# Four graph layers on one core: 98 edge tiles in place of 100, and the second layer's dense bias added by VectorE in PSUM

### What does this kernel compute?

```python
edge_index = jnp.stack([src, dst])
x = _layernorm(x + _L0_gnn_ref(x, src, dst, ...))          # attention, 8 heads, max/exp/sum by dst
x = _layernorm(x + _L1_gnn_ref(x, edge_index, W1, b1, W2, b2))   # two GCN layers, 128 -> 256 -> 128
x = _layernorm(x + _L2_gnn_ref(x, edge_index, W, a_src, a_dst))  # GAT, 4 heads
x = _layernorm(x + _L3_gnn_ref(x, ..., edge_attr_42, ...))       # two relational layers, 10 relations
...
h = x @ W
msgs = h[src] * norm[:, None]
agg = jax.ops.segment_sum(msgs, dst, num_segments=n_nodes)
return agg + b
```

### What was edited?

The tiles are T = 7 x 14 = 98 in place of 10 x 10 = 100. Loops that took four tiles at once now have a last pass of two (`tiles_in`, `ends_pass`). In the weights of edges a partition holds 7 blocks, and 14 x 8 = 112 partitions are used, in place of 10 blocks on 80 partitions. In the first layers' dense part the tile x1b and GpSimd's addition are gone; VectorE adds b2c to p_h2 in place, after ScalarE's copy, and then adds p_h2 and x1. x1 has 5 buffers in place of 3, and they come free by y2.

```diff
-BLOCKS, BLOCK = 10, 10
+BLOCKS, BLOCK = 7, 14
 T = BLOCKS * BLOCK
...
-PASSES = T // UNROLL
+PASSES = (T + UNROLL - 1) // UNROLL
...
+def tiles_in(j):
+
+    return min(UNROLL, T - UNROLL * j)
+
+
+def ends_pass(t):
+    return t % UNROLL == UNROLL - 1 or t == T - 1
...
     def __init__(self, nc, mem, io, W):
+        self.biased = mem.sem("d_h2_biased")
         super().__init__(nc, mem, io, W,
-                         {"xT": 3, "y1": 3, "sq1": 1, "x1": 3, "x1b": 3, "x1T": 2, "g0": 2, "g1": 1, "h2": 2, "y2": 3, "sq2": 1, "x2": 3, "x3": 3},
+                         {"xT": 3, "y1": 3, "sq1": 1, "x1": 5, "x1T": 2, "g0": 2, "g1": 1, "h2": 2, "y2": 3, "sq2": 1, "x2": 3, "x3": 3},
...
         if (g := self.group(s, 29)) is not None:
             self.made(dve, "p_h2", g)
             self.made(dve, "h2", g)
-            self.made(dve, "x1b", g)
+            p = self.P["p_h2"]
+            self.nc.vector.tensor_tensor(p[:, :, :], p[:, :, :], over_tiles(self.W["b2c"]), ALU.add).then_inc(self.biased, 1)
+            self.made(dve, "x1", g)
+            dve.wait_ge(self.biased, g + 1)
             self.left(dve, "y2", "sq2", g)
             self.left(dve, "y2", "x2", g)
             self.left(dve, "y2", "x3", g)
-            self.nc.vector.tensor_tensor(self.buf("y2", g)[:, :, :], self.P["p_h2"][:, :, :], self.buf("x1b", g)[:, :, :], ALU.add).then_inc(self.S["y2"], 1)
+            self.nc.vector.tensor_tensor(self.buf("y2", g)[:, :, :], p[:, :, :], self.buf("x1", g)[:, :, :], ALU.add).then_inc(self.S["y2"], 1)
...
-        if (g := self.group(s, 26)) is not None:
-            self.made(pool, "x1", g)
-            self.left(pool, "x1b", "y2", g)
-            pool.tensor_tensor(self.buf("x1b", g)[:, :, :], self.buf("x1", g)[:, :, :], over_tiles(self.W["b2c"]), ALU.add).then_inc(self.S["x1b"], 1)
         if (g := self.group(s, 16)) is not None:
             self.made(pool, "r1", g)
             self.left(pool, "x1", "p_x1T", g)
-            self.left(pool, "x1", "x1b", g)
+            self.left(pool, "x1", "y2", g)
             self.left_by_store(pool, "x1", g)
...
-        half = BLOCKS // 2
+        half = (BLOCKS + 1) // 2
...
                 for n in range(2):
-                    part = D["scores"][:, n * T // 2:(n + 1) * T // 2, :].rearrange("p t h -> p (t h)")
-                    nc.vector.tensor_tensor(part, part, p_back[n][:, 0:half * P], ALU.subtract).then_inc(s["shifted"], 1)
+                    blocks = range(n * half, min(BLOCKS, (n + 1) * half))
+                    part = D["scores"][:, blocks[0] * BLOCK:(blocks[-1] + 1) * BLOCK, :].rearrange("p t h -> p (t h)")
+                    nc.vector.tensor_tensor(part, part, p_back[n][:, 0:len(blocks) * P], ALU.subtract).then_inc(s["shifted"], 1)
```

More of the change, by code:

```diff
@@ L142, in landed @@
     def landed(self, eng, t):
-        eng.wait_ge(self.sem(t), 16 * (self.stages * (T // GATHERS) + t // GATHERS + 1))
+        eng.wait_ge(self.sem(t), 16 * (self.stages * len(range(t % GATHERS, T, GATHERS)) + t // GATHERS + 1))
     def free(self, eng, t):
@@ L704, in load @@
                     wait(sp, s["multiplied"], j - SOURCES + 1)
-                    sp.dma_start(sources[j % SOURCES][:, :, :].rearrange("p t e -> p (t e)"),
-                                 row_vector(io["src_f"][j * UNROLL * F:(j + 1) * UNROLL * F])).then_inc(s[f"sources_loaded{j % SOURCES}"], 16)
+                    sp.dma_start(sources[j % SOURCES][:, 0:tiles_in(j), :].rearrange("p t e -> p (t e)"),
+                                 row_vector(io["src_f"][j * UNROLL * F:(j * UNROLL + tiles_in(j)) * F])).then_inc(s[f"sources_loaded{j % SOURCES}"], 16)
                 for j in range(3):
@@ L732, in step @@
                         pool.wait_ge(s[f"sources_loaded{k % SOURCES}"], 16 * (k // SOURCES + 1))
-                        part = sources[k % SOURCES][0:T, :, :]
+                        part = sources[k % SOURCES][0:T, 0:tiles_in(k), :]
                         pool.tensor_scalar(part, part, starts[:, 0:1], None, ALU.is_ge).then_inc(s["steps_full"], 1)
@@ L745, in step @@
                         wait(pe, s["hits_full"], j - 1)
-                        for u in range(UNROLL):
+                        for u in range(tiles_in(j)):
                             slots = sources[j % SOURCES][:, u, :]
@@ L773, in step @@
                         wait(dve, s["found_full"], j - 1)
-                        nc.vector.scalar_tensor_tensor(out=hits[j % 2][:, :, :], in0=p_apart[j % 2][:, :, :], scalar=0.0,
-                                                       in1=ordinal[:, :].unsqueeze(1).to_broadcast([F, UNROLL, F]),
+                        n = tiles_in(j)
+                        nc.vector.scalar_tensor_tensor(out=hits[j % 2][:, 0:n, :], in0=p_apart[j % 2][:, 0:n, :], scalar=0.0,
+                                                       in1=ordinal[:, :].unsqueeze(1).to_broadcast([F, n, F]),
                                                        op0=ALU.is_equal, op1=ALU.mult).then_inc(s["hits_full"], 1)
@@ L778, in step @@
                         dve.wait_ge(s["hits_full"], j + 1)
-                        nc.vector.tensor_reduce(found[:, j * UNROLL:(j + 1) * UNROLL], hits[j % 2][:, :, :], AX.X, ALU.max).then_inc(s["found_full"], 1)
+                        nc.vector.tensor_reduce(found[:, j * UNROLL:j * UNROLL + tiles_in(j)], hits[j % 2][:, 0:tiles_in(j), :], AX.X, ALU.max).then_inc(s["found_full"], 1)
                 over_all_tiles(step, places, lambda i: beside.dense.dve(dve, i))
@@ L829, in step @@
                         wait(sp, s["same_full"], j - 1)
-                        sp.dma_start(keys[j % 2][:, :, :].rearrange("p t e -> p (t e)"),
-                                     row_vector(io["dst_f"][k * F:(k + UNROLL) * F])).then_inc(s[f"keys_loaded{j % 2}"], 16)
+                        sp.dma_start(keys[j % 2][:, 0:tiles_in(j), :].rearrange("p t e -> p (t e)"),
+                                     row_vector(io["dst_f"][k * F:(k + tiles_in(j)) * F])).then_inc(s[f"keys_loaded{j % 2}"], 16)
                     if (t := at(k, 3)) is not None and t % UNROLL == 0:
@@ L834, in step @@
                         sp.wait_ge(s["same_full"], j + 1)
-                        sp.dma_start(io["same"][:, t:t + UNROLL, :], same[j % 2][:, :, :]).then_inc(s[f"same_stored{j % 2}"], 16)
+                        sp.dma_start(io["same"][:, t:t + tiles_in(j), :], same[j % 2][:, 0:tiles_in(j), :]).then_inc(s[f"same_stored{j % 2}"], 16)
                 over_all_tiles(step, places, lambda i: beside.dense.sp(sp, i))
@@ L898, in step @@
                         wait(dve, s[f"same_stored{j % 2}"], 16 * (j // 2))
-                        nc.vector.tensor_tensor(same[j % 2][:, :, :], keys[j % 2][:, :, :],
-                                                D["dst_col"][:, t:t + UNROLL].unsqueeze(2).to_broadcast([F, UNROLL, F]), ALU.is_equal).then_inc(s["same_full"], 1)
+                        n = tiles_in(j)
+                        nc.vector.tensor_tensor(same[j % 2][:, 0:n, :], keys[j % 2][:, 0:n, :],
+                                                D["dst_col"][:, t:t + n].unsqueeze(2).to_broadcast([F, n, F]), ALU.is_equal).then_inc(s["same_full"], 1)
                 over_all_tiles(step, places, lambda i: beside.dense.dve(dve, i))
@@ L1065, in clear, with first @@
             pool.memset(m[:, :, :], 0.0).then_inc(self.s["link_cleared"], 1)
+    def first(self, j):
+        return T - UNROLL * j - tiles_in(j) if self.backwards else UNROLL * j
     def load(self, sp, j):
-        n, tiles = j % LOADS, (PASSES - 1 - j if self.backwards else j) * UNROLL
+        n, tiles, count = j % LOADS, self.first(j), tiles_in(j)
         if j < LOADS:
@@ L1071, in load @@
         wait(sp, self.s[self.used], UNROLL * (j - LOADS + 1))
-        sp.dma_start(self.same_[n][:, :, :], self.io["same"][:, tiles:tiles + UNROLL, :]).then_inc(self.s[f"tables_loaded{n}"], 16)
-        sp.dma_start(self.link_[n][self.slot:self.slot + 1, :, :].rearrange("p t e -> p (t e)"),
-                     self.marks[tiles:tiles + UNROLL, :].rearrange("(a t) e -> a (t e)", a=1)).then_inc(self.s[f"tables_loaded{n}"], 16)
+        sp.dma_start(self.same_[n][:, 0:count, :], self.io["same"][:, tiles:tiles + count, :]).then_inc(self.s[f"tables_loaded{n}"], 16)
+        sp.dma_start(self.link_[n][self.slot:self.slot + 1, 0:count, :].rearrange("p t e -> p (t e)"),
+                     self.marks[tiles:tiles + count, :].rearrange("(a t) e -> a (t e)", a=1)).then_inc(self.s[f"tables_loaded{n}"], 16)
     def step(self, sp, k):
@@ L1083, in place @@
     def place(self, t):
-        u = t % UNROLL
-        return (t // UNROLL) % LOADS, UNROLL - 1 - u if self.backwards else u
+        j = t // UNROLL
+        return j % LOADS, (mirrored(t) if self.backwards else t) - self.first(j)
     def ready(self, pe, t):
@@ L1100, in edge_rows @@
 def edge_rows(table, j):
-    return table[N + UNROLL * j * F:N + UNROLL * (j + 1) * F, :].rearrange("(t p) f -> p t f", p=F)
```

(64 more changed lines are left out.)

### Where does the old version spend its time?

The page is one execution under the profiler, slowest core; times in us unless marked ns, Lnnn a source line. Parts: engine busy times, 40 slices in busy tenths (PEclk is TensorE's granted clock), DMA queues, the critical chain, the costliest instruction groups (busy, mean ns, idle before and its releaser), DMA issues. The chain is left out here.

```text
span 2447.9 us, 51153 instructions
## 1 busy us (share of the span) xinstructions
PE 2072.3 (85%) x12429; PEld 1603.0 (65%) x12429; DVE 1931.7 (79%) x6246; ACT 1535.6 (63%) x4995; POOL 1480.0 (60%) x1755
## 2 busy tenths in 40 slices
PE   4999889888867749997777997566769999899995
PEld 3887777777655539996665996456646666555553
DVE  4655999999779977885775776588768888698885
ACT  2777666666668867775665886477734444355553
POOL 2776888888644445554785773222246556478886
PEclk9999999999989979998998998899879999899998
DMA  6676667666544445655785554344343333212221
GB/s 128 233 233 214 226 226 231 225 230 225 195 146 151 144 139 159 191 176 158 240 250 162 182 194 138 117 137 149 121 127 83 87 89 88 70 50 67 64 66 37
DMA packets 291546, 376.19 MB, mean 154 GB/s; under 512 B 59002, under 2 KB 142896, under 8 KB 291258
## 3 DMA queue, kind: packets, MB, share of 16 engines
q1 hardware_dynamic: 253128, 321.34, 41.0%
q0 software_dynamic: 25600, 51.09, 7.7%
q10 hardware_dynamic: 12530, 0.50, 0.4%
HBM read 167.38 MB, written 206.80 MB: 153 GB/s over the span
## 5 line engine op out<-in xcount | busy, mean ns | idle before, releaser
L1985 DVE SCALAR_TENSOR_TENSOR phase_added<-phase_p_w,relation,phase_added 128x128 f32<-128x128 f32 x1200 | 344.8, 343 | 11.2 <-PE phase_p_w L1899 8.5
L1899 PE MATMUL phase_p_w<-w_rel,phase_rowsT 128*128 128x512 f32 (+1 forms) x600 | 260.5, 527 | 0.4 <-ACT phase_rowsT L1951 0.4
L315 PE MATMUL phase_p_h<-W2c,phase_g 128*128 128x128 f32 x1568 | 206.2, 287 | 58.7 <-ACT phase_g L268 44.6
L473 POOL TENSOR_TENSOR phase_o<-phase_y,phase_r 128x512 f32<-128x512 f32 x98 | 106.7, 1089 | 244.0 <-DVE phase_r L279 243.1
L315 PEld LDWEIGHTS phase_p_h<-W2c,phase_g 128*128 128x128 f32 x1568 | 195.9, 201 | 85.8 <-issue 83.4
L1899 PE MATMUL phase_p_w<-w_rel2c,phase_rowsT 128*128 128x512 f32 (+1 forms) x600 | 245.2, 527 | 0.4 <-ACT phase_rowsT L1951 0.4
L803 POOL DMA_INDIRECT phase_rows<-H,src_row x200 | 195.6, 978 | 57.7 <-issue 40.2
L803 POOL DMA_INDIRECT phase_rows<-X,src_row x200 | 191.7, 959 | 63.7 <-PE phase_p_T L1584 39.6
L253 ACT ACTIVATE phase_sq<-phase_y 128x512 f32<-128x512 f32 x294 | 181.6, 632 | 48.2 <-DVE phase_y L382 44.5
L322 PE MATMUL phase_p_g<-phase_x1T,W 128*128 128x512 f32 x392 | 204.6, 604 | 2.2 <-PEq L694 1.3
L274 DVE TENSOR_REDUCE phase_ss<-phase_sq 128x4 f32<-128x512 f32 x294 | 198.5, 675 | 3.1 <-ACT phase_sq L253 2.0
(11 more groups left out here) (268 smaller groups left out, 6651.8 us busy)
## 6 DMA issues: line engine op xcount, KB each, us to landing
H<-phase_h SPq DMA_DIRECT2D x196, 256.0 KB, 3.1
X<-phase_x SPq DMA_DIRECT2D x196, 256.0 KB, 3.2
phase_same<-same_keys SPq DMA_DIRECT2D x175, 256.0 KB
phase_xT<-in_x_columns SPq DMA_DIRECT2D x98, 256.0 KB, 3.7
Z<-phase_x SPq DMA_DIRECT2D x98, 256.0 KB
phase_x<-X SPq DMA_DIRECT2D x98, 256.0 KB, 3.6
out<-phase_o SPq DMA_DIRECT2D x98, 256.0 KB
H<-R SPq DMA_DIRECT2D x50, 256.0 KB, 2.5
```

What stands on the lines that cost most here:

```text
L315: last = self.nc.tensor.matmul(self.P["p_h2"][:, t, :], self.buf(f"g{k}", g)[:, t, :], self.W["W2c"][:, k, :], start=(k == 0), stop=(k == 1))
L1899: nc.tensor.matmul(p_w[(PARTS * (t % UNROLL) + n) % BANKS][:, 0:b - a, :], rowsT[v][:, :], w[:, a:b, :], start=True, stop=True).then_inc(s ...
L1985: nc.vector.scalar_tensor_tensor(out=added[v][r % 2][:, :], in0=p_w[(PARTS * (t % UNROLL) + n) % BANKS][:, r % RG, :], scalar=plane(D["rel ...
```

### What were the times without the change?

| what | us |
|---|---|
| median of 3 runs | 2446.22 (2440.66 to 2448.28) |
| the profiled execution | 2449.7, span 2447.9 |
| busy: PE (TensorE) | 2072.3 (85%) |
| busy: VectorE (DVE) | 1931.7 (79%) |
| busy: ScalarE (ACT) | 1535.6 (63%) |
| busy: GpSimd (POOL) | 1480.0 (60%) |

### Did it help?

Faster: a run takes 3.6% less time than it did.

The changed kernel took 2355.79 us (median of 4 runs, 2353.64 to 2357.48), the kernel before 2445.59 us beside it. The ratio is 0.9635, 95% interval 0.9616 to 0.9653: 89.8 us or 3.7% less. The profiled execution has a span of 2352.0 us, 95.9 us less than the one before.

The account below looks back on a forecast made before the run. VectorE, busy 399 of 407 us, was taken to bound the attention messages, with PE next. The terms -24 +5 +8 -11 -14 -4 -2 = -42 were shaded to about -32: 2414 us, 2390 to 2437 eight times in ten.

Parts of the forecast that it names:

- VectorE taken for the limit: Attention messages beside the dense first layers: VectorE, busy 399 of 407 us, was taken as the limit.
- -24 us: Attention messages: VectorE's net of about -0.45 us per group over some 54 groups.
- what PE allows: Attention messages: PE, busy for 365 us of the stage, was the next limit, allowing a gain up to 40 us.
- The saving inside VectorE: Attention messages: every second product of queries and keys would wait 1.1 to 1.3 us less for GpSimd.
- The cost of VectorE's addition: First layers' dense part: adding the bias in PSUM gives VectorE about 0.69 us per group of 512 rows.
- +8 us: Attention rows, behind the attention messages: VectorE is busy 179 of 220 us, so 15 groups there cost about +8.
- +5 us: Before the attention messages: PE has the long queue, so VectorE's extra 0.69 us costs little, +5.
- The tiles were undersized: All tile stages: two tiles fewer, 98 for 100, were put at about -31 us.
- the two relation stages: Relation stages: 278 us for 100 tiles in the last, so 4 x 2.8 = 11 us saved in two stages.
- five others: Five other stages: with 1 to 2 us per tile, two tiles fewer save 14 us.
- the weights of edges: Maxima over edges: shorter scans and like operations, -5 us for both stages, against four more key loads in each, +3.
- The shading: Whole kernel: the sum of -42 us was shaded to about -32, since PE and the DMA take part of each gain.

### Why was the prediction wrong?

The prediction was 2414 us, from 2390 to 2437, and the time is 2355.79. The direction was right and the gain of 90 us was put at 32.

**Main cause of the bias's gain.** In the attention messages, the stage in which VectorE multiplies queries by keys for each tile of edges beside the dense first layers, GpSimd's in-order queue set the pace. For each group of dense work, four gathers of 0.96 us with gaps of 0.16 to 0.30 us, two scalings of rows of 1.05 us and the addition of the bias to x1 of 1.28 us followed each other, and filled 390 of 398 us. Taking the addition out of the queue brought a group of dense work and its two tiles from 8.0 to 7.1 us, and then PE was busy for 342 of 344 us. That PE is the next limit is read from this; no run took work off PE. The bias moved alone, with 100 tiles, saved 43.3 us (2406.89 us against 2450.19). When a memset of 1.18 us that nobody uses took the addition's place in the queue of the changed kernel, the stage went back from 3.54 to 3.99 us per tile and the kernel to 2402.75 us.

**The step that failed: VectorE taken for the limit.** I took the 399 us of busy VectorE in 407 us as the limit, counted how much less its products would wait for GpSimd (1.1 to 1.3 us per group) against its new addition of 0.69 us, and came to -0.45 us per group, -24 us. The wait itself was real: the product had a median of 1.69 us. But when one of its operands was read from PSUM, in the kernel before with GpSimd's work unchanged, it took 0.28 us, VectorE's busy time fell by 129 us, and the kernel took 2450.71 us against 2450.19. The wait in VectorE was slack that the full GpSimd had made. The sum that was needed is GpSimd's: 1.28 us and the gap of 0.16 us behind it out of 8.0 us, down to what PE allows, 7.1 us. I had named what PE allows, up to 40 us, and counted on 24 of it; all of it was gained, 0.93 us per group, 46 us for some 49 pairs of tiles, and two fewer tiles made 8 us more. The saving inside VectorE was undersized as well: the mean product fell from 1600 to 710 ns, 1.8 us less for the two products of a group where 1.1 to 1.3 were forecast.

The Trainium skill, "SBUF — State Buffer", section "SBUF: two separate sides", says that a VectorE instruction with two SBUF inputs and a GpSimd instruction that reads SBUF exclude each other for the whole length of whichever starts first. By that rule the two cannot overlap, and the trace agrees: with two SBUF inputs 98 of 100 products ended 0.13 to 0.17 us after the end of a GpSimd addition or scaling, and with one SBUF input none took over 0.28 us. On which of the two waits the measurement differs: by the records the product starts 0.5 us ahead of the addition, and it is the product that waits. Whether the wait costs time is another question; here it cost none. "Perfetto Trace Analysis" of the Trainium skill, section "Identifying the Most-Contended Engine", takes the engine with the highest occupancy for the most contended one, and calls occupancy for Vector, Scalar and GPSIMD also a fair measure of how close one is to roofline. The measurement differs here: VectorE was 393.6 of 398 us busy, of which 129 us could be removed with no effect on the time, and GpSimd, which set the pace, was busy for 346.3.

**The cost of VectorE's addition** was rightly sized where it was exposed. One addition takes 0.69 us, as forecast. For the attention rows, a later stage, I had +8 us; with the bias moved alone their first to last tile took 9.6 us more (180.6 against 171.0), and leaving the addition out of the changed kernel saved 11 us there. So VectorE's time counts nearly in full in that stage. For the time ahead of the attention messages I had +5 us, and this was wrong in its sign: with the bias moved alone the first product started 8.2 us earlier (243.1 us against 251.3). Why was not looked into, so this stays open. In the attention messages the addition cost 4 us. In all, the kernel without it took 2339.60 us, 16 us less than the changed kernel.

**The tiles were undersized.** I put them at about -31 us: 11 in the two relation stages, 14 in five others, 4 in the attention messages after one group moves to a later stage, and 2 in the weights of edges. Alone they saved 51.9 us. By the starts of instructions in the traces of the kernel before and of the one with the tiles alone, 13 us of this are in the relation stages, 21 in four of the others (hidden rows 5.1, output rows 6.0, GAT messages 2.2, GAT rows 7.9), 6 in the attention messages and attention rows together (7.6 less and 1.8 more), and 7.6 in the two stages of edge weights. Another 4.5 us went between the output rows and the GAT messages, which I had not counted and did not trace. I had divided the windows roughly, and taken 2.8 us per tile for the relation stages, where first and last starts before the change give 3.06 and 2.93. In the two stages of edge weights, 4.6 and 3.0 us shorter and not 2 in all, the first scans of the maxima over edges took 2.0 us in place of 2.8, and the four further loads of keys did not show.

**The shading.** The terms added to -42 us and were shaded to -32, on the ground that PE and the DMA take part of each gain. The measured gain was larger than the unshaded sum, so the shading only added to the miss.

### What carries over to other kernels?

When two engines are both almost full, correct both busy times before choosing the one that sets the pace. Add the short gaps ahead of each gather to the busy time of the engine that issues them, and take off the busy time of the other what its instructions spend waiting for the first; here 390 us and 265 us of a stage of some 398 us were left. Test it by taking the wait away (here one operand in PSUM) and see whether the time moves, and by putting a useless instruction of the same length into the other queue. Then bound the gain by the idle time of the next engine; here all of it was reached. Take the cost of a tile from first and last starts in every stage.

### What did the runs show of the hardware?

- In the attention messages before the change, 48 of 100 VectorE products with two SBUF operands ended 0.13 to 0.17 us after the end of GpSimd's addition, 50 as long after the end of one of its scalings, and the other two took 0.28 us. One of the first kind started at 434.29 us and ended at 436.24, while the addition ran from 434.79 to 436.07, behind a gather that ended at 434.77. Beside a gather alone, after the change, 45 products took 0.28 or 0.29 us. So the gather did not hold the product, and it was held from about 0.5 us ahead of the addition's own record. One of these 45, the first of the stage, had a scaling next behind its gather and was not held; why is not known.
- In the attention rows, where VectorE's time counts nearly in full, a spare GpSimd addition that reads SBUF made the stage 15 us longer (196.8 against 181.4 us) and a spare memset 0.6 us (182.0). From first to last tile VectorE was busy for 161 us in the changed kernel, 171 with the spare addition and 164 with the memset, for the same instructions. That fits a hold of VectorE which does cost time in this stage. The mean granted clock of TensorE there was also lower with the spare addition, 0.85 against 0.91 and 0.92 with the memset. Which of VectorE's instructions were held was not looked into, so this stays open.
